# A routed mixture-of-experts tower: raising matrices resident in SBUF and copied by ScalarE, lowering matrices loaded in one copy

**Profile.** The page is one execution under the profiler, slowest core; times in us unless marked ns, Lnnn a source line. Parts: engine busy times, 40 slices in busy tenths (PEclk is TensorE's granted clock), DMA queues, the critical chain, the costliest instruction groups (busy, mean ns, idle before and its releaser), DMA issues.

```text
span 2509.1 us, 42864 instructions
## 1 busy us (share of the span) xinstructions
PE 1468.5 (59%) x11377; PEld 1165.2 (46%) x11377; DVE 1375.7 (55%) x6253; ACT 704.7 (28%) x1474; POOL 1850.6 (74%) x1940
## 2 busy tenths in 40 slices
PE   4554567776666675777677777537566655554000
PEld 3443456555555554555565655436444434443000
DVE  5567666666665566666655666545653333333222
ACT  1111133333233332333333433213332222222000
POOL 6377777777677777777777777777777777777776
PEclk8777778888877877888888888768776776676555
DMA  6963346666537775665677878547788888887222
GB/s 239 381 248 137 97 121 190 176 181 181 152 114 222 229 207 170 194 180 174 189 229 229 248 228 238 164 122 234 210 250 256 249 246 241 239 248 206 69 71 62
DMA packets 570883, 490.53 MB, mean 195 GB/s; under 512 B 59793, under 2 KB 527506, under 8 KB 570642
## 3 DMA queue, kind: packets, MB, share of 16 engines
q1 hardware_dynamic: 509202, 361.85, 47.6%
q0 software_dynamic: 61440, 125.95, 17.6%
HBM read 298.81 MB, written 188.74 MB: 194 GB/s over the span
## 4 chain that ended last, share of the span: by engine, by line
POOL 44%; PE 18%; issue 17%; DVE 16%; DVEq 3%; DMA 1%; ACT 0%; POOLq 0%; SPq 0%
POOL y_got L507 28%; POOL x_dram L496 12%; POOL gath L483 4%; PE ps_b L945 3%; PE ps_u L1042 2%; PE ps_e L1008 2%; DVE xn L701 2%; PE ps_y L1052 1%; PE ps_a L970 1%; PE ps_x L907 1%; DVE stats L679 1%; PE ps_b L955 1%; DVE spent L855 1%; PE ps_a L907 1%; PE ps_b L977 1%
## 5 line engine op out<-in xcount | busy, mean ns | idle before, releaser
L496 POOL DMA_INDIRECT x_dram<-xn,idx x768 | 750.5, 977 | 290.6 <-issue 232.0
L507 POOL DMA_INDIRECT y_got<-y_dram,idx x768 | 728.4, 948 | 234.1 <-issue 233.5
L1042 PE MATMUL ps_u<-x_cols,w_exp 128*64 128x128 f32 x4352 | 388.7, 335 | 160.6 <-DVE hid L876 159.4
L867 DVE SCALAR_TENSOR_TENSOR acc<-y_got,weight,acc 128x128 f32<-128x128 f32 x768 | 270.8, 353 | 346.8 <-DMA y_got<-y_dram,idx 290.9
L483 POOL DMA_INDIRECT gath<-emb,ids x384 | 365.6, 952 | 118.2 <-issue 116.0
L1042 PEld LDWEIGHTS ps_u<-x_cols,w_exp 128*64 128x64 f32 x4352 | 308.1, 170 | 221.5 <-issue 212.6
L907 PE MATMUL ps_x<-ident,x_rows 128*128 128x128 f32 x1088 | 209.9, 326 | 280.3 <-DMA x_rows<-x_dram 279.7
L907 PEld LDWEIGHTS ps_x<-ident,x_rows 128*128 128x128 f32 x1088 | 152.3, 168 | 348.5 <-DMA x_rows<-x_dram 305.3
L541 ACT ACTIVATE x_cols<-ps_x 128x512 f32<-128x512 f32 x272 | 162.1, 596 | 415.6 <-PE ps_x L907 377.7
L876 DVE TENSOR_TENSOR hid<-gated,ps_u 128x256 f32<-128x256 f32 x272 | 113.6, 418 | 300.3 <-ACT gated L545 299.4
L1052 PE MATMUL ps_y<-w_exp,hid 64*128 64x128 f32 x2176 | 242.3, 352 | 0.8 <-ACT y_rows L555 0.8
(11 more groups left out here) (165 smaller groups left out, 2191.5 us busy)
## 6 DMA issues: line engine op xcount, KB each, us to landing
w_exp<-experts SPq DMA_DIRECT2D x1088, 128.0 KB
x_rows<-x_dram SPq DMA_DIRECT2D x272, 256.0 KB
y_dram<-y_rows SPq DMA_DIRECT2D x272, 256.0 KB
x_dram<-y_rows SPq DMA_DIRECT2D x12, 4096.0 KB, 27.6
x_dram<-xn,idx POOLq DMA_INDIRECT x768
y_got<-y_dram,idx POOLq DMA_INDIRECT x768
out<-res SPq DMA_DIRECT2D x32, 256.0 KB, 4.0
acc<-out SPq DMA_DIRECT2D x32, 256.0 KB, 4.6
```

What stands on the lines that cost most here:

```text
L496: pool.indirect_dma_start(x_dram[g % BUFS], bass.IndirectOffsetOnAxis(ap=idx[:, s, c, k:k + 1], axis=0), xn2[:, s % XN_RING, c, :], None). ...
L507: pool.indirect_dma_start(y_got[:, r % YG_RING, k, :], None, y_dram[g % BUFS][0:QUADS[g] * QUAD * P, :], bass.IndirectOffsetOnAxis(ap=idx[ ...
L867: last = dve.scalar_tensor_tensor(out=part, in0=y_got[:, r % YG_RING, k, :], scalar=weight[:, s, c, k:k + 1], in1=part, op0=ALU.mult, op1= ...
L1042: last = pe.matmul(ps_u[above, at], w_exp[:, q % W_RING, j, half * INTER:(half + 1) * INTER], chunk(x_cols[:, q % 2, :], j), start=True, s ...
```

**Starting point.**

| | before |
|---|---|
| time, median of 3 | 2515.41 us |
| time of the profiled execution | 2510.8 us |
| its span | 2509.1 us |
| PE busy | 1468.5 us, 59% |
| DVE busy | 1375.7 us, 55% |
| ACT busy | 704.7 us, 28% |
| POOL busy | 1850.6 us, 74%, x1940 |
| POOL, scatter of rows, L496, x768 | 750.5 us, 977 ns each |
| POOL, gather of results, L507, x768 | 728.4 us, 948 ns each |
| POOL, gather of embeddings, L483, x384 | 365.6 us, 952 ns each |
| DMA, all queues | 490.53 MB |
| DMA of `w_exp`, x1088 | 128.0 KB each |
| largest shares of the chain that ended last | POOL 44%, PE 18%, issue 17%, DVE 16% |

**Task.**

```python
h = tok(byte_sequence, emb_2, emb_3, emb_4, proj_w, proj_b)      # three gathers, one projection
h = h + attn(layernorm(h), ...)
x = layernorm(h)
top_vals, top_idx = jax.lax.top_k(x @ w_gate.T, 6)
expert_weights = softmax(top_vals)
...
x1 = silu(einsum('td,eid->tei', x, w1))       # raising: w1 and w3, 64 x 128 per expert
x3 = einsum('td,eid->tei', x, w3)
y  = einsum('tei,eid->ted', x1 * x3, w2)      # lowering: w2, 64 x 128 per expert
routed = einsum('ted,te->td', y, comb)        # comb: expert_weights at top_idx, else 0
out = h + routed + shared(x)
```

**Modification.** All 64 experts' raising matrices (w1 and w3 turned, 32 KB in each partition, 4 MB in all) are loaded once, ahead of the clearing of the DRAM buffers, into `w_all`. For each quad ScalarE reads the four owners into its registers and makes four copies of 128x128 from `w_all` into a ring of three, `w_up`; this stands in its stream behind the SiLU of the quad before and ahead of the copying out of the quad before that one. The lowering matrix is still loaded for each block, in one copy of 32 KB instead of inside 128 KB, to the 64 partitions in which it is used. TensorE waits for ScalarE's copies before it raises, and for the load only before it lowers.

```diff
-        w_exp = sb("w_exp", [P, W_RING, QUAD, 2 * P])
+        w_all = sb("w_all", [P, EXPERTS * P])
+        w_up = sb("w_up", [P, UP_RING, QUAD, P])
+        w_down = sb("w_down", [P, W_RING, PAIRS, P])
...
+            sp.dma_start(w_all[:, :], up).then_inc(s_w_all, 16)
             sp.wait_ge(s_zero, 1)
...
                 for j, e in enumerate(owners):
-                    sp.dma_start(w_exp[:, q % W_RING, j, :], experts[bass.ds(e, 1), :, :].rearrange("e p n -> p (e n)")
-                                 ).then_inc(s_w_load[q % W_RING], 16)
+                    sp.dma_start(w_down[INTER * (j % 2):INTER * (j % 2 + 1), q % W_RING, j // 2, :],
+                                 down[bass.ds(e, 1), :, :].rearrange("e p n -> p (e n)")).then_inc(s_w_load[q % W_RING], 16)
...
+            def take_weights(q):
+                g = group_of_quad(q)
+                n = q - QUAD0[g]
+                if q == 0:
+                    act.wait_ge(s_w_all, 16)
+                if n == 0:
+                    act.wait_ge(s_owner_row[g % LAYOUTS], 16 * (g // LAYOUTS + 1))
+                if q >= UP_RING:
+                    act.wait_ge(s_up_ps, q - UP_RING + 1)
+                _, owners = nc.values_load_multi_w_load_instructions(
+                    owner_row[0:1, g % LAYOUTS, n * QUAD:(n + 1) * QUAD], engines=[mybir.EngineType.Activation],
+                    min_val=0, max_val=EXPERTS - 1)
+                for j, e in enumerate(owners):
+                    last = act.activation(w_up[:, q % UP_RING, j, :], w_all[:, bass.ds(e * P, P)], ACT.Copy)
+                last.then_inc(s_w_up, 1)
...
                             up_gate(u)
+                        if q is not None:
+                            take_weights(q)
                         if y is not None:
                             y_out(y)
...
             def raise_(q):
                 pe.wait_ge(s_xc, q + 1)
-                pe.wait_ge(s_w_load[q % W_RING], 16 * QUAD * (q // W_RING + 1))
+                pe.wait_ge(s_w_up, q + 1)
...
             def lower(q):
                 pe.wait_ge(s_hid, q + 1)
+                pe.wait_ge(s_w_load[q % W_RING], 16 * QUAD * (q // W_RING + 1))
```

More of the change, by code:

```diff
@@ L46 @@
 XN_RING, RANK_RING, RES_RING, ACC_RING, YG_RING = 4, 2, 2, 4, 8
-X_RING, W_RING, Y_RING = 3, 4, 4
+X_RING, W_RING, UP_RING, Y_RING = 3, 4, 3, 4
 LAYOUTS = 2
@@ L86, in rounds, with build @@
     return dispatch, quads, combine
-def build(nc, x, emb, proj_t, rows, basis_t, coeff_t, wg_t, sg_t, su_t, sd_t, experts, x_dram, y_dram, out):
+def build(nc, x, emb, proj_t, rows, basis_t, coeff_t, wg_t, sg_t, su_t, sd_t, up, down, x_dram, y_dram, out):
     ctx = ExitStack()
@@ L292, in build @@
         s_w_load = [sem(f"s_w_load{b}") for b in range(W_RING)]
+        s_w_all = sem("s_w_all")
+        s_w_up = sem("s_w_up")
         s_xc_ps = sem("s_xc_ps")
@@ L1041, in raise_ @@
                         at = slice((half * PAIRS + j // 2) * P, (half * PAIRS + j // 2 + 1) * P)
-                        last = pe.matmul(ps_u[above, at], w_exp[:, q % W_RING, j, half * INTER:(half + 1) * INTER],
+                        last = pe.matmul(ps_u[above, at], w_up[:, q % UP_RING, j, half * INTER:(half + 1) * INTER],
                                          chunk(x_cols[:, q % 2, :], j), start=True, stop=True)
@@ L1052, in lower @@
                     last = pe.matmul(chunk(ps_y[j % 2], j // 2), chunk(hid[above, q % 2, :], j // 2),
-                                     w_exp[above, q % W_RING, j, P:2 * P], start=True, stop=True)
+                                     w_down[above, q % W_RING, j // 2, :], start=True, stop=True)
                 last.then_inc(s_y_ps, 1)
@@ L1077 @@
     a = {k: np.asarray(v) for k, v in inputs.items()}
-    up = np.concatenate([a["L0_ffn_w1"], a["L0_ffn_w3"]], axis=1).transpose(0, 2, 1)
-    down = np.concatenate([a["L0_ffn_w2"], a["L0_ffn_w2"]], axis=1)
+    up = np.concatenate([a["L0_ffn_w1"], a["L0_ffn_w3"]], axis=1).transpose(2, 0, 1).reshape(P, EXPERTS * P)
     arrays = {
@@ L1093 @@
         "sd_t": a["L0_ffn_w_sd"].T.reshape(SHARED, P, P).transpose(1, 0, 2),
-        "experts": np.concatenate([up, down], axis=2),
+        "up": up,
+        "down": a["L0_ffn_w2"],
     }
@@ L1102 @@
     build(nc, ap["x"], [ap["emb_2"], ap["emb_3"], ap["emb_4"]], ap["proj_t"], ap["rows"], ap["basis_t"],
-          ap["coeff_t"], ap["wg_t"], ap["sg_t"], ap["su_t"], ap["sd_t"], ap["experts"],
+          ap["coeff_t"], ap["wg_t"], ap["sg_t"], ap["su_t"], ap["sd_t"], ap["up"], ap["down"],
           x_dram, y_dram, out.rearrange("s (c p) d -> s p c d", c=CHUNKS))
```

**Estimate beforehand.** GpSimd's indirect transfers, with sequencing and waits for indices, were taken to bound 2484.6 of the 2509.1 us span. Gain at most 24.7 us; ScalarE's work adds 14 us, with a tail: 2527 us predicted, range 2503 to 2570.

**Effect.** About level: a run takes 0.30% more time than it did.

The kernel takes 2522.2 us with the change (median of 9 runs, 2515.1 to 2527.82) against 2515.41 us before (9 runs, 2512.06 to 2516.46): a ratio of 1.0030, 95% interval 1.0019 to 1.0040. That is slower by 6.8 us, and the runs spread wider, over 12.7 us instead of 4.4. The execution that was profiled is the fastest of the nine and takes what the median before takes, so its trace shows less than the usual loss; a trace of an execution as long as the median stands among the experiments.

A forecast was written before the change was run, and what follows sets the result against it.

The forecast's parts named there:

- 14 us of loss: In some 14 rounds without gathers, ScalarE's added work of up to 16 us a round leaves 1 us a round over.
- nothing changes: In rounds where results are gathered, GpSimd is full and ScalarE has room, so the change costs no time there.
- GpSimd's issues of indirect transfers: Whole kernel: 1920 issues, busy 1844.5 us plus 581.5 us of sequencing, bound it; the change touches none of them.
- the only gain that was on offer: GpSimd's waits for indices, 58.6 us in all; without the first of 33.9 us, at most 24.7 us to gain.
- The rival way: Lighter queue brings rows sooner, tower rounds shorten, most of 24.7 us goes: about 2493 us; faster by over 0.2%: 0.17.
- a copy takes 297 ns, forecast 270: On ScalarE, one copy of 128 columns should take some 0.27 us, four of them 1.1 us a quad.
- reading the numbers of a quad's four experts: On ScalarE, reading four owners costs at most 1.5 us, SyncE's cost; with the copies up to 2.6 us a quad.
- The forecast counted the load's bytes: Weight loads: 96 KB less in each of 1088, about 107 of 490.53 MB, and 4 MB added once; off the bounding path.

**Why the prediction was right, and where its path was wrong.**

The forecast was slower, 2527 us, in a range of 2503 to 2570 us; 2522.2 us was measured, so the sign and the size hold. The path that it gave to them did not: its 14 us of loss were to come from ScalarE's work in rounds that lost nothing, and the 6.8 us measured came from rounds in which it said that nothing changes. That the time fell near the forecast is luck.

**That GpSimd's issues of indirect transfers bound the kernel: right.** It has 1920 of them, 1.25 us apart, and they are the same after (1851.7 us busy against 1850.6). A fifth less traffic, 388 instead of 491 MB, therefore gave nothing back, and the waits for indices ahead of scatters, the only gain that was on offer, stayed at 58.1 against 58.6 us. The rival way, that rows landing sooner would shorten the tower's rounds and save most of 24.7 us, did not happen.

**That ScalarE's extra work would lengthen the rounds without gathers by 1 us each, 14 us in all: this is the term that failed.** A round takes one sequence through embedding, attention and routing, with expert quads (four blocks of 128 rows) between; in 14 rounds with quads no results are gathered yet. The term was worth nothing. In the first 118 quads, which end with these rounds, no rows are asked for more than 4.4 us earlier or later than before (those of quad 104 at 1197.05 us before and 1198.57 us after), and GpSimd waits no longer there than before. The sizes under it were fair: a copy takes 297 ns, forecast 270, and reading the numbers of a quad's four experts costs some 0.95 us, forecast at most 1.5. ScalarE, busy for 36% of the span after, had room for them.

**That in the rounds with gathers "nothing changes", because GpSimd is full and ScalarE has room: wrong, and here lies the loss.** It looked at GpSimd and ScalarE and not at SyncE, whose queue issues every plain load and store of a quad. The forecast counted the load's bytes; what the stream pays is the issue. A load of 32 KB to 64 partitions takes SyncE 469 ns, the one of 128 KB to 128 partitions took 333 ns, and the issue behind the four takes 0.59 instead of 0.43 us, so a quad, with four loads and one store behind them, costs SyncE about 0.67 us more (2.44 - 1.93 + 0.59 - 0.43). In the last rounds, five quads each, the quads became slower than GpSimd: from quad 217 to quad 267, ten rounds, the kernel before needs 30.2 us a round, GpSimd's 24 issues take 30.0 us, and the change needs 32.8 us. With the loads of 32 KB and without the copies it is 32.4 us, with the copies and loads of 64 KB 30.5 us.

The Trainium skill, "Perfetto Trace Analysis", section "What 'DMA-bound' means", names a sequencer track that is solid with DMA slices as a bound of its own, whose profiled time is the generation of descriptors and not the movement of data. The traces agree that the issue is not the movement: the load of the same matrix in 64 KB to 128 partitions has twice the bytes and a shorter issue, 333 against 469 ns. Solid the track was not: between 1980 and 2310 us SyncE still waited 45.5 us for results and free buffers after, 56.8 us before.

**The main cause.** Two delays meet in the last quads, and only together do they use up the lead that GpSimd's gathers have over VectorE, a ring of eight chunks of gathered rows (128 tokens, six gathers each). The longer issues alone, with no copies by ScalarE, put the last quad's rows 36.8 us late, with no loss of time (ratio 0.9998); ScalarE's copies with loads of 128 KB put them 12.6 us late, with no loss (1.0002); together they were 45 and 53 us late in two profiled executions. VectorE, which does its part of the quads and the adding up in one order, then freed the ring of gathered rows too late: GpSimd waited 5.8 and 15.4 us, and the kernel took 0.30% and 0.33% longer. Three numbers show it. With the same matrix loaded twice over, 64 KB to 128 partitions, so that an issue takes 333 ns, and the copies kept, the ratio is 1.0000 (0.9991 to 1.0009). With four chunks more in the ring, the quads as late as ever, it is 0.9995 (0.9986 to 1.0004). With two chunks fewer, it is 1.0097 (1.0081 to 1.0112), and GpSimd waits 29.6 us.

How ScalarE's copies delay the quads stays open. That they stand in ScalarE's order ahead of the copying out of results, so that SyncE stores these later, was argued, and the waits do not bear it out: for results to store SyncE waited, between 1938 and 2300 us, 56.3 us before, 64.6 us with copies and loads of 128 KB (last rows 12.6 us late) and 66.2 us with copies and loads of 64 KB (4.1 us late). TensorE's mean granted clock was 0.68 in the first of these two between 1980 and 2310 us, and 0.71 in the second as before; what part it has was not tested.

**What to carry to other kernels.**

A queue that issues transfers is an engine with a budget of its own: add up the issue times of a tile's transfers against the bound of the stage, since a transfer with fewer bytes can be the longer issue. Where a bounding engine is uncoupled from the rest by a ring, work off its path is free until the ring's lead is used up, and two changes that are each free can cost together; so look at how far the late end of the other stream is from the ring's edge, and not only at whether the bounding engine waits today. A sign of it is the idle time of the consumer before its data. Between 1938 and 2350 us VectorE waited 138.6 us for gathered rows before, 63.0 us with the copies and loads of 64 KB, and not at all with the change; but not at all either with the loads of 32 KB alone, which lost nothing, so this idle time runs out before time is lost. Growing or shrinking the ring by a known number of entries tells in one run whether that is where time goes.

**What the runs showed of the hardware.**

- The issue of a plain transfer on SyncE went by its shape and not by its bytes: 333 ns for 128 rows of 1,024 B (128 KB) and for 128 rows of 512 B (64 KB), 469 ns for 64 rows of 512 B (32 KB), with medians over 1088 issues that repeat to the nanosecond from kernel to kernel. Why 64 rows take longer was not found; the runs have no other number of rows. The Trainium skill, "DMA: Bandwidth & Descriptors", section "Anatomy of one DMA — SWDGE (gpsimd) path", calls the generation of descriptors a small, variable cost. That is said of GpSimd's path, and no run here measures it there; on SyncE's path the difference of 136 ns, four times a quad, made most of the delay of the quads.
- A transfer's shape was paid for by the next one too: the store issued right behind the four loads took 0.43 us after loads of 128 partitions and 0.59 us after loads of 64.
- ScalarE read the numbers of four experts into its registers, with the start of the copies, in about 0.95 us. On SyncE the stretch between a quad's request for rows and its first load, which holds the same reading and waits of its own, took 1.54 us at 1321 us before.
